# New call order on every engine, new PSUM banks and a per-tile split of batch 1 in an 8-core audio-tower kernel

### What does this kernel compute?

```python
xs = x.reshape(B, -1, SEGMENT_SIZE, D)[:, :, ::DILATION_RATE, :]      # x padded to (16, 768, 192)
attn = softmax(einsum('bnqd,bnkd->bnqk', xs, xs) / sqrt(D))
h = einsum('bnqk,bnkd->bnqd', attn, xs).reshape(B, -1, D)             # (16, 384, 192)

n = layernorm(h)
q, k, v = n @ Wq.T + bq, n @ Wk.T + bk, n @ Wv.T + bv                 # 12 heads of 16
q, k = softmax(q, axis=-1), softmax(k, axis=-2)
kv = einsum('bhnd,bhne->bhde', k, v) / sqrt(16)
h = h + einsum('bhnd,bhde->bhne', q, kv) @ Wp.T + bp

logits = layernorm(h) @ weights_in.T                                  # 21 nodes
# step: idx = clip(2 * idx + 1 + (logits[idx] > 0), 0, 20), ten times from 0
# coeff: gelu of the logit that led to each node on the way, summed by node
h = h + coeff @ weights_out
```

### What was edited?

The call lists of all engines are reordered. On PE, batch 0's first tile is transposed ahead of batch 1's segment values, the projection of the router (which needs `wp_nat`) comes after the second tile's transpose, the query/value matmuls are split into three passes and two, and the fillers are other in number and place. ACT rounds the first weights after batch 0's tokens. Batch 1's y is transposed and split by tile. Every PSUM buffer has another bank; waits stand in the lists. The DMA issues are as before except for the waits of the stores. The diff is cut to the parts named here.

```diff
-        S_BANK = (0, 1)
-        SEG_PT_BANK = (2, 3)
-        H_BANKS = ((4, 5, 6), (0, 1, 7))
-        ROUTER_BANK = WP_ROUTER_BANK = 7
-        YT_BANKS = ((4, 5, 6), (0, 1))
-        K_BANKS = ((2, 3), (7, 0))
-        QV_BANKS = ((4, 5, 6), (1, 4, 5))
-        KV_BANK = (6, 1)
-        MIX_BANK = (2, 4)
-        Q_CH_BANKS = ((3, 6), (5, 7))
-        OUT_BANKS = ((2, 3, 6), (4, 5, 7))
-        COEF_BANKS = (0, 1)
-        FFN_BANKS = OUT_BANKS
+        S_BANK = (5, 2)
+        SEG_PT_BANK = (7, 7)
+        H_BANKS = ((6, 0, 1), (7, 5, 1))
+        ROUTER_BANK, WP_ROUTER_BANK = 3, 6
+        YT_BANKS = ((4, 2, 7), (2, 1, 6))
+        K_BANKS = ((3, 0), (6, 2))
+        K_TOK_BANKS = ((7, 1), (7, 2))
+        QV_BANKS = ((0, 4, 5), (2, 4, 3))
+        KV_BANK = (4, 1)
+        MIX_BANK = (4, 3)
+        Q_CH_BANKS = ((0, 5), (0, 0))
+        OUT_BANKS = ((6, 4, 0), (7, 6, 5))
+        COEF_BANKS = ((3, 7), (1, 4))
+        FFN_BANKS = ((6, 3, 1), (5, 2, 4))
...
-        def yt_ps(b, c, part):
-
-            if b == 0:
-                return bank(YT_BANKS[b][part])[:, c * P:(c + 1) * P]
-            return bank(YT_BANKS[b][c])[:, 0:NT * P]
-
-        TOKEN_PARTS = ([slice(t * P, (t + 1) * P) for t in range(NT)], [slice(0, NT * P)])
-
-        def parts_before(b, part):
-            return sum(len(TOKEN_PARTS[i]) for i in range(b)) + part
+        def h_ps(b, t):
+            return bank(H_BANKS[b][t])[:, 0:D + 1]
+
+        def yt_ps(b, t):
+            return bank(YT_BANKS[b][t])[:, 0:2 * P].rearrange("p (c q) -> p c q", q=P)
...
         @block.gpsimd
...
+            fill_mask()
+            clear_identity()
+            pool.wait_ge(mask_filled, 1)
+            cut_mask_below()
+            pool.wait_ge(mask_cut, 1)
+            cut_mask_above()
+            build_ones()
+            build_identity()
+            pool.wait_ge(var1_done, 1)
             first_deviations(0, 0)
+            pool.wait_ge(var1_done, 2)
             first_deviations(0, 1)
+            pool.wait_ge(var1_done, 3)
             first_deviations(0, 2)
+            pool.wait_ge(rest_high_done, 1)
+            low_second_weights(ALL_COLUMNS)
...
         @block.scalar
...
             nc.scalar.preload_act_table(ACT.Exp)
+            act.wait_ge(s_shifted, 1)
             exponentials(0)
-            round_weights(0)
+            act.wait_ge(seg_pt_done, 1)
             blocks(0)
-            round_rest()
+            act.wait_ge(seg_rz_done, 1)
             tokens(0, 0)
+            act.wait_ge(s_shifted, 2)
             exponentials(1)
+            act.wait_ge(seg_rz_done, 2)
             tokens(0, 1)
+            act.wait_ge(seg_rz_done, 3)
             tokens(0, 2)
+            act.wait_ge(w_a_loaded, 16)
+            round_first_weights(ALL_COLUMNS)
+            act.wait_ge(seg_pt_done, 2)
             blocks(1)
-            round_weights(1)
-            project_router()
+            act.wait_ge(rest_loaded, 16)
+            round_rest(ALL_COLUMNS)
+            act.wait_ge(yt_done, 1)
+            round_second(0, 0)
+            round_first(0, 0)
+            act.wait_ge(yt_high_b_done, 1)
+            repeat_second(0, 0)
+            act.wait_ge(seg_rz_done, 4)
             tokens(1, 0)
-            round_first(0, 0)
-            round_second(0, 0)
+            act.wait_ge(seg_rz_done, 5)
             tokens(1, 1)
-            repeat_second(0, 0)
+            act.wait_ge(yt_done, 2)
             round_first(0, 1)
             round_second(0, 1)
+            act.wait_ge(seg_rz_done, 6)
             tokens(1, 2)
+            act.wait_ge(w_b_loaded, 16)
+            round_second_weights(ALL_COLUMNS)
...
         @block.vector
...
             first_moments(0, 2)
-            first_variances(0, 1)
+            dve.wait_ge(rstd1_done, 1)
+            normalise(0, 0)
+            dve.wait_ge(moments1_done, 3)
             first_variances(0, 2)
-            normalise(0, 0)
+            dve.wait_ge(w_high_a_done, 1)
+            low_first_weights(ALL_COLUMNS)
+            dve.wait_ge(rstd1_done, 2)
+            normalise(0, 1)
+            dve.wait_ge(rstd1_done, 3)
+            first_spreads(0)
+            dve.wait_ge(h_done, 4)
             segment_sums(1, 0)
-            normalise(0, 1)
+            dve.wait_ge(yt_high_a_done, 1)
+            left_of_second(0, 0)
+            dve.wait_ge(h_done, 5)
             segment_sums(1, 1)
+            left_of_first(0, 0)
+            dve.wait_ge(h_done, 6)
+            segment_sums(1, 2)
+            dve.wait_ge(h_copied, 4)
+            first_statistics(1, 0)
             normalise(0, 2)
-            first_statistics(1, 0)
-            segment_sums(1, 2)
-            left_of_first(0, 0)
-            left_of_second(0, 0)
+            dve.wait_ge(stats1_done, 4)
             first_moments(1, 0)
+            dve.wait_ge(yt_high_b_done, 2)
+            left_of_first(0, 1)
+            dve.wait_ge(moments1_done, 4)
+            first_variances(1, 0)
+            left_of_second(0, 1)
...
+            add_router(1, 2)
+            dve.wait_ge(h2_done, 5)
+            second_statistics(1, 1)
+            dve.wait_ge(steps_taken4, 1)
+            left_path(0)
             second_moments(0, 2)
-            second_statistics(1, 0)
+            dve.wait_ge(stats2_done, 4)
+            second_moments(1, 0)
+            dve.wait_ge(stats2_done, 5)
+            second_moments(1, 1)
+            deepest_nodes(0)
+            dve.wait_ge(left_begun, 1)
+            longer_left_path(0)
+            add_attention(1, 2)
+            dve.wait_ge(moments2_done, 5)
+            second_variances(1, 0)
...
         @block.tensor
...
+            passes = [(0, w_hi, 0), (0, w_lo, 0), (2, w_hi, 0), (1, w_hi, 1), (3, w_lo, 1)]
+
+            def queries_and_values_begin(b, t):
+                for i in range(3):
+                    c, w, a = passes[i]
+                    last = nc.tensor.matmul(qv_ps(b, t), yt[b][:, c, t * P:(t + 1) * P], w[:, a, 0:QVR], start=(i == 0), stop=(i == len(passes) - 1))
+            def queries_and_values(b, t, first=0):
+                for i in range(first, len(passes)):
+                    c, w, a = passes[i]
+                    last = nc.tensor.matmul(qv_ps(b, t), yt[b][:, c, t * P:(t + 1) * P], w[:, a, 0:QVR], start=(i == 0), stop=(i == len(passes) - 1))
+                last.then_inc(qv_done, 1)
...
-            keep_warm(ROUTER_BANK, 4)
+            keep_warm(7, 6)
+            pe.wait_ge(x_ch_first_loaded, 16)
             scores(0, 0)
-            keep_warm(ROUTER_BANK, 2)
+            keep_warm(7, 4)
+            pe.wait_ge(x_ch_loaded[0], 16)
             scores(0, 1)
             scores(0, 2)
-            keep_warm(H_BANKS[0][0], 4)
+            keep_warm(7, 6)
+            pe.wait_ge(seg_exp_done, 1)
+            pe.wait_ge(ident_built, 1)
             transpose_exponentials(0)
-            keep_warm(H_BANKS[0][0], 2)
+            pe.wait_ge(x_ch_loaded[1], 16)
             scores(1, 0)
+            pe.wait_ge(w_in_centred, 1)
+            transpose_router()
             scores(1, 1)
             scores(1, 2)
-            transpose_router()
-            keep_warm(H_BANKS[0][0], 2)
+            pe.wait_ge(seg_pt_copied, 1)
+            pe.wait_ge(x_tok_loaded[0], 16)
             segment_values(0, 0)
             segment_values(0, 1)
             segment_values(0, 2)
-            keep_warm(COEF_BANKS[0], 2)
+            keep_warm(7, 2)
+            pe.wait_ge(seg_exp_done, 2)
             transpose_exponentials(1)
-            project_router()
-            keep_warm(COEF_BANKS[0], 4)
+            keep_warm(6, 6)
+            pe.wait_ge(y_done, 1)
+            transpose_tile(0, 0)
+            pe.wait_ge(seg_pt_copied, 2)
+            pe.wait_ge(x_tok_loaded[1], 16)
             segment_values(1, 0)
             segment_values(1, 1)
-            transpose_tile(0)
             segment_values(1, 2)
-            transpose_tile(1)
-            transpose_tile(2)
-            queries_and_values(0, 0)
-            queries_and_values(0, 1)
-            queries_and_values(0, 2)
-            transpose_chunk(0)
-            transpose_chunk(1)
+            pe.wait_ge(y_done, 2)
+            transpose_tile(0, 1)
+            pe.wait_ge(wp_nat_loaded, 16)
+            project_router()
+            pe.wait_ge(yt_low_a_done, 1)
+            queries_and_values_begin(0, 0)
+            pe.wait_ge(y_done, 3)
+            transpose_tile(0, 2)
+            pe.wait_ge(yt_low_a_done, 2)
+            queries_and_values_begin(0, 1)
+            pe.wait_ge(w_low_b_done, 1)
+            pe.wait_ge(w_high_b_done, 1)
+            queries_and_values(0, 0, first=3)
+            pe.wait_ge(yt_low_b_done, 2)
+            pe.wait_ge(yt_ones_done, 2)
+            queries_and_values(0, 1, first=3)
+            pe.wait_ge(y_done, 4)
+            transpose_tile(1, 0)
+            pe.wait_ge(yt_low_a_done, 3)
+            queries_and_values_begin(0, 2)
+            pe.wait_ge(yt_low_b_done, 3)
```

(255 more changed lines are left out.)

662 lines of the change are left out of this document (312 added, 350 removed).

### Where does the old version spend its time?

One profiled execution on the slowest core, in us unless ns is written; L12 is line 12 of the kernel. 1 busy time (PEld: TensorE's weight loads), 2 busy tenths in 40 slices (PEclk: granted clock), 3 DMA queues, 4 the chain that ended last, 5 costly groups with the idle time before them and its releaser, 6 DMA issues.

```text
span 48.2 us, 1147 instructions; the slowest of 8 cores (47.6 to 48.2 us)
## 1 busy us (share of the span) xinstructions
PE 40.4 (84%) x266; PEld 29.4 (61%) x266; DVE 32.8 (68%) x134; ACT 23.7 (49%) x67; POOL 13.5 (28%) x36
## 2 busy tenths in 40 slices
PE   0889969916969969999999999999997999879700
PEld 0314615607456737889999999999995964326200
DVE  0784182036993799999999868278949899838610
ACT  1900030096985597008989897999052014183100
POOL 1673000000978004620001600000701787750000
PEclk9999999999999999999999999999999999999955
DMA  0189499999300000000000000000000000000183
GB/s 0 43 181 186 147 270 295 316 307 254 92 9 7 0 14 7 0 0 0 0 0 0 0 0 0 0 0 14 0 0 7 0 0 0 7 0 0 67 309 113
DMA packets 2502, 3.19 MB, mean 66 GB/s; under 512 B 240, under 2 KB 1792, under 8 KB 2496
## 3 DMA queue, kind: packets, MB, share of 16 engines
q1 hardware_dynamic: 2464, 3.10, 23.5%
q0 software_dynamic: 32, 0.02, 0.5%
HBM read 2.53 MB, written 0.59 MB: 65 GB/s over the span
## 4 chain that ended last, share of the span: by engine, by line
PE 47%; DMA 16%; issue 9%; SPq 9%; DVE 8%; ACT 3%; DVEq 0%; ACTq 0%
DMA wp_nat<-wp_nat_dram 16%; PE psum L875 13%; PE psum L857 7%; PE psum L922 5%; PE psum L892 4%; PE psum L900 3%; PE psum L941 2%; PE psum L882 2%; PE psum L910 2%; PE psum L947 2%; PE psum L805 2%; PE psum L831 2%; PE psum L931 2%; SPq L247 2%; SPq L245 1%
## 5 line engine op out<-in xcount | busy, mean ns | idle before, releaser
L947 PE MATMUL psum<-warm 128*128 128x512 bf16 x32 | 9.7, 424 | 1.4 <-DVE warm L486 1.4
L875 PE MATMUL psum<-w_hi,yt 128*128 128x416 f32 x18 | 5.7, 369 | 0.5 <-DVE yt L557 0.5
L922 PE MATMUL psum<-mix,q_ch 97*128 97x224 f32 (+1 forms) x24 | 5.2, 356 | 0.3 <-DVE mix L599 0.3
L232 POOL TENSOR_TENSOR q_norm<-q_exp,q_rsum 128x288 f32<-128x288 f32 x2 | 1.9, 958 | 12.0 <-DVE q_rsum L580 12.0
L947 PEld LDWEIGHTS psum<-warm 128*128 128x128 bf16 x32 | 2.9, 103 | 3.8 <-issue 1.9
L922 PEld LDWEIGHTS psum<-mix,q_ch 97*128 97x128 f32 (+1 forms) x24 | 4.3, 189 | 0.6 <-issue 0.6
L311 POOL TENSOR_TENSOR rstd<-var,minus_half 128x1 f32<-128x1 f32 x6 | 3.2, 544 | 4.0 <-DVE var L538 4.0
L875 PE MATMUL psum<-w_lo,yt 128*128 128x416 f32 x12 | 4.2, 353 | 0.0
L875 PEld LDWEIGHTS psum<-w_hi,yt 128*128 128x128 f32 x18 | 3.4, 188 | 1.2 <-issue 1.2
L285 POOL TENSOR_TENSOR w_lo<-rest_raw,rest_hi 128x608 fp32r<-128x608 f32 x1 | 1.5, 1472 | 7.9 <-ACT rest_hi L356 7.9
L816 PE MATMUL psum<-x_tok,seg_pt 128*128 128x193 f32 x12 | 2.5, 333 | 1.3 <-ACT seg_pt L345 1.3
(11 more groups left out here) (101 smaller groups left out, 97.1 us busy)
## 6 DMA issues: line engine op xcount, KB each, us to landing
w_raw<-w_qkv_dram SPq DMA_DIRECT2D x2, 304.0 KB, 7.0
x_tok<-x_tok_dram SPq DMA_DIRECT2D x2, 288.0 KB, 6.9
rest_raw<-w_rest_dram SPq DMA_DIRECT2D x1, 304.0 KB, 7.2
x_ch<-x_ch_dram SPq DMA_DIRECT2D x1, 288.0 KB, 4.9
out<-result SPq DMA_DIRECT2D x1, 288.0 KB, 2.2
x_ch<-x_ch_dram SPq DMA_DIRECT2D x1, 192.0 KB, 3.2
out<-result SPq DMA_DIRECT2D x1, 192.0 KB, 2.0
wp_ext<-wp_t_dram SPq DMA_DIRECT2D x1, 168.0 KB, 7.3
```

Of the source, the lines that this page charges most:

```text
L232: return vec.tensor_tensor(by_head(q_norm[b][:, :, half_heads]), by_head(q_exp[b][:, :, half_heads]), q_rsum[b][:, :, g * GH:(g + 1) * GH] ...
L875: last = nc.tensor.matmul(qv_ps(b, t), yt[b][:, c, t * P:(t + 1) * P], w[:, a, 0:QVR], start=(i == 0), stop=(i == len(passes) - 1))
L922: last = nc.tensor.matmul(bank(OUT_BANKS[b][t])[:, 0:XD], q_ch[b][0:k, g, t * P:(t + 1) * P], mix[b][0:k, g, :], start=(g == 0), stop=(g = ...
L947: nc.tensor.matmul(bank(free_bank)[:, 0:wide * P].rearrange("p (r c) -> p r c", c=P), still, still.unsqueeze(1).to_broadcast([P, wide, P]) ...
```

### How fast was the old version?

| | us |
|---|---|
| time, median of 3 runs | 50.49 (50.28 to 52.4) |
| span of the profiled execution, core 1 (its own time is not listed) | 48.2 |
| spans of the 8 cores | 47.6 to 48.2 |
| granted TensorE clock by core | 0.963 to 0.999 |
| PE busy | 40.4 (84%) |
| DVE busy | 32.8 (68%) |
| ACT busy | 23.7 (49%) |
| POOL busy | 13.5 (28%) |
| load of wp_nat, issue to landing | 5.73 to 13.58 |
| last queue entry of the stores | 46.19 |

### What did the forecast say?

PE's work was taken to bound the stretch to attention's end (busy 21.28 of 21.54 us). Attention 0.7 us sooner and 0.3 us at the end sum to -1.0 us: 50.49 becomes 49.5 us, range 48.2 to 50.8 us.

### Did it help?

The kernel now needs 2.7% more time.

| | before | changed |
|---|---|---|
| time, median, us | 50.39 (50.21 to 52.4) | 51.58 (51.51 to 51.72) |
| ratio, with its 95% interval | | 1.027 (1.022 to 1.032): slower |
| spans of cores 0 to 7, us | 48.0, 48.2, 47.9, 48.1, 47.6, 48.0, 48.2, 47.6 | 49.8, 49.9, 48.3, 48.2, 49.4, 47.8, 49.6, 50.0 |
| mean of the 8 spans | 47.95 | 49.13 |
| mean, first score maximum starts | 6.12 | 6.66 (6.27 to 7.70) |

The intervals of all ratios leave out the executions in which one die ran slower, such as the 52.4 us of the kernel before.

The account below looks back on a forecast made before the run.

Parts of the forecast that it names:

- the end: Behind attention: the last reciprocal root no longer queues so late on POOL, worth an estimated 0.3 us.
- The start: Up to the first query/value matmul: weight rounding moved off the path lets that matmul start 1.8 us sooner, near 16.1 us.
- The middle: Query/value work to attention's end: y pieces arrive one by one, PE idles between early passes, giving back 1.1 us.
- The rival named in the prediction: Middle: late pieces cost PE 2.5 us, end gains nothing, about 51.2 us; no own chance, slower by over 2% got 0.12.

Follow-up runs that it names:

- second profile: The changed kernel measured again with no edit, on another chip: 51.59 us, ratio 1.015 (1.004 to 1.026) against the kernel before.
- two other profiles with ten and two: Changed kernel with old last-stage fillers plus either batch 0's leaves and store ahead (50.48 us, ratio 0.997) or POOL's subtraction held (49.71 us, ratio 0.980).

### Why was the prediction wrong?

The main cause of the slowdown is the last stage, from the end of attention to the last store: 10.6 us for 8.9 us (means of eight cores; 11.0 us in a second profile), against a gain of 0.55 us ahead of it (0.25 us in the second). The forecast was 49.5 us with 0.3 us gained in this stage; measured were 51.58 us. Putting back the old fillers and the old order of leaves and store there, and nothing else, brought the changed kernel from 51.6 to 50.5 us, level with the kernel before (ratio 0.997, 0.993 to 1.001).

**The step that failed: the end.** The forecast gave the last stage a gain of 0.3 us, because the last reciprocal root would queue less on POOL, and counted neither the smaller number of fillers nor the later stores. It lost 1.7 us instead. The term of 0.3 us failed too: from DVE's last variance to the end of the last root it took 0.95 us for 1.14, but that variance came 2.6 us behind attention for 2.2, so the root ended 0.2 us later behind attention and not sooner. What the stage lost, by parts:

- *The clock, about 0.7 to 1.2 us of mean core time.* The first coefficients, now behind batch 1's tree steps in DVE's list, come 2.6 us behind attention instead of 1.95 us, and six fillers cover 1.5 us of that instead of ten 2.3 us. PE stood idle for 1.7 us ahead of the first coefficient transpose, for 0.2 us before the change; then the granted clock fell to 0.50 (1.2 GHz), on four of eight cores ahead of 44 us, and their last eight leaf matmuls took 2.28 us where cores with the clock up took 1.24 us. With the old numbers of fillers again (ten and two), and nothing else, every core kept the clock through its leaves, the way from attention to the last addition was 6.8 us for 7.5 to 8.0 us, and the time fell by 0.74 us. The fillers are no guarantee: of the 16 cores in two other profiles with ten and two, four lost the clock in their last leaves. Nor are they the whole of it: in the kernel before, the same cut left the time as it was (ratio 0.999, 0.994 to 1.004) and cost this way 0.25 us on the mean core, as half of the leaves were done before the clock fell. That it takes the late coefficients as well is read from the two traces; they were not put back alone. The Trainium skill, "TensorE: Matmul & The Clock Gate", section "What's actually happening", has the array's clock set by how busy PE has been recently, with two states, 1.2 and 2.4 GHz; the trace agrees, with 1.00 and 0.50 and nothing but mixtures of the two.
- *The stores, 0.8 us.* Batch 0's third addition is now the fourth in DVE's list, behind batch 1's first, so batch 0's store waits for four results instead of three, and the additions of both batches come in one run. On a core with its clock up the three stores were issued at 44.52, 44.98 and 45.45 us, 0.46 us apart, where they were 1.0 and 0.45 us apart before, and the last landed 2.5 us after its issue instead of 1.9 us. From the last addition to the end it took 3.1 us for 2.3 us. With batch 0's leaf, addition and store put ahead again, and nothing else, it took 2.5 us, and the time fell by 0.62 us with the clock still lost.
- *The rest, 0.2 us:* with the clock kept, attention's end to the last addition is 6.8 us for 6.55 us, as much as the last root comes later. That both are DVE's new order is argued from the timeline; it was not run.

**The start: right up to the first y, wrong behind it.** The first y was forecast near 13.7 us, and came at 13.1 to 14.6 us (mean 13.5) for 14.6 to 15.5 us. The first query/value matmul was forecast 1.8 us sooner, at 16.1 us, and came at 17.0 us for 17.55 us (means), 0.5 us sooner. The missing step is the second y: 1.52 us instead of 0.38 us, on every core, behind POOL's subtraction of 1.64 us (the low part of the second weights), which the change had moved from 12.07 us, where DVE had statistics, reciprocals and operations that read PSUM and none took over 0.36 us, to just ahead of this y. With the subtraction held until the y was written, the y took 0.37 us, the path to the end of attention was 1.0 us shorter, and the kernel took 50.06 us, ratio 0.988 (0.982 to 0.993). This is the largest single effect of any edit (1.5 us), but it is a gain not had: the kernel before reaches the end of attention later still. The Trainium skill, "SBUF — State Buffer", section "SBUF: two separate sides", states that VectorE (DVE) and GpSimd (POOL) share one pair of ports as an exclusive lock, held for a whole instruction, if the VectorE operation runs in a two-port mode, or has two inputs in SBUF and the GpSimd operation reads SBUF. The trace agrees in that the y (SBUF to SBUF) was held to the end of the subtraction, and with the subtraction moved, the y that then fell under it took 0.65 us, while statistics of 128x192 beside it stayed at 0.34 us. In which mode the y ran no run here shows.

**The middle: no loss, where 1.1 us was forecast,** because DVE was to hand over the pieces of y late. From the first query/value matmul to the end of attention it took 21.5 us as before, on PE busy throughout, though DVE had 19.0 us of work in it for 18.2 us. DVE was full but never late. This error and the one at the start cancel: attention ended 0.55 us sooner on the mean core, 0.7 us was forecast. That this number came out nearly right is luck.

**The rival named in the prediction** (batch 1's pieces are handed over late, PE loses 2.5 us in the middle, 51.2 us) came near the measured time for the wrong reason: no such wait exists in the trace.

**The time is that of the slowest core.** The clock rises at another moment on each core: one took 0.26 us for each filler from 4.5 us on, another 0.47 us until 6.6 us. The change puts the lead fillers at low clock onto the path, and the first score maximum starts at 6.3 to 7.7 us for 5.9 to 6.4 us. At the end the three earliest cores of the first profile kept the clock until 45.0 us or later and finished their last addition at 44.9 to 45.0 us. Of the other five, the later a core had started, the later it lost the clock, at 42.1 to 44.9 us, so that early and late ones finished alike, at 46.5 to 46.8 us. In the second profile all eight cores did so (46.5 to 47.0 us). So taking away the loss at the end leaves the late cores as the slowest. That this is why the fillers and the stores gave 0.74 and 0.62 us alone and 1.1 together is argued; the difference of 0.25 us is hardly more than the spread of the runs.

### What carries over to other kernels?

A reordering that brings the last stage forward must keep PE fed through it: compare the idle time ahead of the last matmuls and the granted clock there, core by core, and see when the first of the final stores can go. When a long POOL operation moves, look at what DVE does from SBUF to SBUF in its new place; here one wait on POOL was worth 1.5 us. Fillers are to be judged with the order around them, as the same cut left the time as it was in one order and cost 0.7 us in the other.

### What was not expected of the hardware?

- With fewer lead fillers PE waited on one core 0.95 us for a load and 0.69 us for the exponentials. In between four fillers took 1.04 us, the price at full clock, but from 8.3 us to past 14 us the granted clock was 0.50, and six segment-value matmuls took 2.30 us instead of 1.25 us.
- Within one execution of the changed kernel some cores ran their last leaf matmuls at 1.2 GHz and others at 2.4 GHz (2.28 and 1.24 us for eight), with the same instructions and spans of 47.8 to 50.0 us.
- A DVE operation of 0.38 us that started 0.24 us behind a POOL operation of 1.64 us lasted 1.52 us, and ended 0.1 us behind it.
